# Three engines share the first rows, relation tables are made in the second layer, and edge pairs start at the fifth tile

## The chip, the cores and the metric

The kernel runs on one core of a Trainium2 chip. The time is the device time of one execution in microseconds (us). Engines are named as the profile names them: PE is the matrix engine (PEld its weight loads), DVE the vector engine, ACT the scalar engine, POOL the GpSimd engine, SP the engine that here only issues DMAs. 

## The reference

A graph of 3,125 nodes with 256 features, 53,125 directed edges sorted by destination (self loops among them). Four blocks, each added to the running x; every block begins with a layer norm without weights.

```python
x = x + gcn3(layernorm(x))      # three graph layers, gelu after the first two
x = x + experts8(layernorm(x))  # 8 dense experts, softmax routing, batch norm, relu
x = x + relgnn(layernorm(x))    # 16 relations, gated messages, segment sum, relu
x = x + top2ffn(layernorm(x))   # top-2 of 8 experts, gelu, final layer norm
# one graph layer:
h = x @ W
msg = h[src] * (dinv[src] * dinv[dst])[:, None]   # dinv = (in-degree + 1) ** -0.5
out = segment_sum(msg, dst, n) + b
```

The change touches only what happens before and inside the three graph layers.

## The kernel before, in words

**Tiles and strips.** Nodes lie in 25 tiles of 128. A graph layer is a dense product: an adjacency matrix of edge counts (sources by destinations, bf16) times the rows. The destinations are cut into seven strips of 4, 4, 4, 4, 3, 3, 3 tiles. A strip's counts lie in `counts[c % 2]`, a buffer of 25 x 552 bf16 per partition. There are 21 turns (three layers of seven strips). `dense_tile(n, i)` (L665) issues six matmuls for tile i of turn n: the rows are held as three bf16 parts (hi, mid, lo) of two halves each. Layer 1 counts the edges while it multiplies; layers 2 and 3 load the stored counts by DMA.

**Counting.** Edges come in 416 groups of 128, two groups make a pair, two pairs a quad. The strips have 18, 19, 19, 19, 15, 16 and 12 quads. For each pair POOL makes a one-hot of sources (L503), ACT a second one in two steps (L1016, L1019), DVE a one-hot of destination keys (`key_columns`, L1380), PE multiplies them (L644, L646), and DVE adds the result into the strip (`add_pair`, L1390). Four buffers hold one-hots. Strip 0 is counted before anything is multiplied. In turn n of layer 1 (n below 6) the pairs of strip n+1 stand between the dense tiles, one quad per tile, from tile 6 on. `dense_begin` waits until every pair of its own strip is added. The strip's buffer has to be zero first (`zero`, L495, five POOL memsets of 128 x 2760), then `begin_counts` (L1373) writes the self loops. `y_products` (L687) multiplies the last turn's sum with the layer's weights, in tile 3 of each turn.

**Before the first row.** DVE turns the edge list into columns, waits for PE and then makes, for 52 groups of 1,024 destinations, a one-hot of the low 7 bits (128 values) and one of the high part (25 values), L1238 and L1240; PE multiplies them (L616) into a histogram of in-degrees, 128 by 25. After the last, DVE makes tables: L1270 to L1307 for the counting, L1309 to L1323 for the relation block that runs much later (source indices, `rel_key`, and the places of `held_tab`). Then batch norm parameters, the moments of x (25 x L1331), the degrees, and the flag `plan_ready`. On it DVE makes 25 normalised rows (L1361), ACT the hi part of each (L1027), POOL subtracts it (`less_hi`, L508), ACT makes mid (L1008), POOL lo (`less_mid`, L512). POOL and ACT interleave this with the source one-hots of strip 0, in a written order: one quad, then one `less_hi`, then one `less_mid` of the row before.

There is no planner: each engine runs its own list in the order of the code, and semaphores tie the lists together.

## Time and profile before

| what | value |
|---|---|
| median of three runs | 2397.6 us (2396.34 to 2397.74) |
| the profiled execution | 2397.64 us, its span 2395.8 us |
| PE busy | 2181.6 us (91% of the span) |
| DVE, ACT, POOL busy | 1136.4, 615.7, 815.0 us |
| chain that ended last | PE 82%, DVE 6%, issue 3%, POOL 3%, ACT 2%, DMA 2% |
| granted PE clock, mean | 0.982 of full |

The span is what the hardware profiler saw between the first and the last instruction; 1.8 us of the time lie around it. Busy shares are averages over stages: until about 184 us PE hardly multiplies anything that counts, from about 480 us on it is almost always busy. An idle engine costs nothing unless the chain waits for it.

### The profile page before, as it was taken

What the parts mean: (1) busy time and instruction counts of PE and PEld (TensorE: products, weight loads), DVE (VectorE), ACT (ScalarE), POOL (GpSimd) and SP (SyncE); (2) the same over time, 40 slices, a digit from 0 to 9 for tenths busy, and PEclk for the clock granted to TensorE, in tenths of its full rate; (3) what the DMA queues carried; (4) which work ended last, traced back from release to release, by engine and by line L of the source; (5) the groups of instructions that cost most, each with busy time, mean ns of one, the idle gap of its engine ahead of it and who ended that gap; (6) DMA issues with size and microseconds to landing.
All of it is one profiled execution on the core that took longest, in us unless ns stands there. A gap on an engine that the chain in (4) does not pass through costs nothing.

```text
span 2395.8 us, 31565 instructions
## 1 busy us (share of the span) xinstructions
PE 2181.6 (91%) x10782; PEld 1599.7 (67%) x10829; DVE 1136.4 (47%) x3054; ACT 615.7 (26%) x1129; POOL 815.0 (34%) x984
## 2 busy tenths in 40 slices
PE   4247999999999999999999999699999999997997
PEld 3213445465455546777777778589999999995776
DVE  6985877810000001234343433377767676762122
ACT  0055655611220000223333333301112121102131
POOL 1287888911113000000000000376666666650200
PEclk9998999999999999999999999799999999998999
DMA  4001122123313313000000001233333333311000
GB/s 111 0 1 56 56 81 71 42 77 113 107 42 109 96 56 113 1 1 12 1 12 12 1 25 45 70 111 96 97 96 97 96 97 96 96 52 36 11 22 21
DMA packets 110382, 139.84 MB, mean 58 GB/s; under 512 B 16255, under 2 KB 96072, under 8 KB 110104
## 3 DMA queue, kind: packets, MB, share of 16 engines
q1 hardware_dynamic: 86984, 79.72, 10.6%
q0 software_dynamic: 19968, 57.96, 8.8%
q8 instruction: 88, 1.44, 0.2%
q10 hardware_dynamic: 3280, 0.21, 0.1%
q14 instruction: 62, 0.51, 0.1%
HBM read 110.69 MB, written 27.16 MB: 58 GB/s over the span
## 4 chain that ended last, share of the span: by engine, by line
PE 82%; DVE 6%; issue 3%; POOL 3%; ACT 2%; DMA 2%; DVEq 1%; SPq 0%; PEld 0%; POOLq 0%; PEldq 0%
PE ps L665 22%; PE ps L867 14%; PE ps L884 11%; PE ps L797 7%; PE ps L814 7%; PE ps L837 6%; PE ps L973 4%; PE ps L959 3%; PE ps L687 3%; PE ps L644 2%; DVE hbs L1390 1%; POOL hau L503 1%; PE ps L646 1%; DVEq L1399 1%; DMA hau<-node_table,idx_src 1%
## 5 line engine op out<-in xcount | busy, mean ns | idle before, releaser
L561 POOL DMA_INDIRECT hau<-node_table,idx_src x416 | 396.9, 954 | 953.9 <-issue 851.1
L867 PE MATMUL ps<-hbs,hau 128*128 128x256 f32 x1600 | 405.5, 379 | 0.0
L884 PE MATMUL ps<-hau 128*128 128x192 f32 x1664 | 337.3, 329 | 23.3 <-DVE hau L1557 23.2
L884 PEld LDWEIGHTS ps<-hau 128*128 128x128 f32 x1664 | 292.7, 191 | 46.9 <-issue 18.3
L867 PEld LDWEIGHTS ps<-hbs,hau 128*128 128x128 f32 x1600 | 293.8, 190 | 22.3
L1586 DVE TENSOR_TENSOR hau<-ps,hau 128x384 f32 x416 | 230.9, 555 | 149.7 <-PE ps L884 136.9
L665 PE MATMUL ps<-slot,hau 128*128 128x512 bf16 (+2 forms) x1179 | 246.0, 353 | 3.9 <-DVE slot L1390 2.7
L1541 DVE SCALAR_TENSOR_TENSOR hbs<-ps,rout,hbs 128x256 f32<-128x256 f32 x200 | 88.8, 480 | 307.3 <-PE ps L797 307.3
L1094 ACT ACTIVATE hau<-zero_bf 128x4096 f32<-128x4096 bf16 x25 | 90.2, 3615 | 450.9 <-PE ps L867 450.9
L1128 ACT ACTIVATE slot<-ps,bn_t,bn_s 128x640 f32<-128x640 f32 x160 | 141.1, 884 | 251.5 <-PE ps L814 133.2
L503 POOL TENSOR_SCALAR hau<-iota_w,hau 128x128 bf16<-128x128 f32 x236 | 175.7, 751 | 82.1 <-PE ps L646 48.4
L665 PE MATMUL ps<-hbs,hau 128*128 128x384 bf16 (+1 forms) x888 | 185.3, 351 | 2.6 <-DVE hbs L1390 2.2
L665 PEld LDWEIGHTS ps<-slot,hau 128*128 128x128 bf16 x1200 | 116.5, 98 | 103.7 <-issue 3.9
L797 PE MATMUL ps<-hau,slot 128*128 128x256 f32 x800 | 179.6, 380 | 1.0 <-ACT slot L1128 1.0
L837 PE MATMUL ps<-slot,hbs 128*128 128x320 f32 (+1 forms) x640 | 175.6, 427 | 3.9 <-ACT slot L1128 3.9
L1411 DVE COPY xs<-ps 128x512 f32<-128x512 f32 (+1 forms) x21 | 13.3, 632 | 331.7 <-PE ps L674 331.7
L797 PEld LDWEIGHTS ps<-hau,slot 128*128 128x128 f32 x800 | 151.6, 190 | 24.6 <-ACT slot L1128 1.4
L1557 DVE TENSOR_SCALAR hau<-iota_spot,rel_key,value 128x192 f32<-128x192 f32 x416 | 165.2, 398 | 0.0
L837 PEld LDWEIGHTS ps<-slot,hbs 128*128 128x128 f32 x640 | 119.1, 190 | 47.5 <-ACT slot L1128 5.8
L644 PE MATMUL ps<-hau 128*128 128x500 bf16 x236 | 98.4, 417 | 48.7 <-DVE hau L1380 23.5
L665 PEld LDWEIGHTS ps<-hbs,hau 128*128 128x128 bf16 x900 | 86.8, 97 | 74.1 <-ACT xs L1039 1.5
L1380 DVE TENSOR_TENSOR hau<-hau 128x600 bf16<-128x600 f16 x236 | 130.7, 559 | 0.2
(273 smaller groups left out, 2657.2 us busy)
## 6 DMA issues: line engine op xcount, KB each, us to landing
slot<-counts SPq DMA_DIRECT2D x4, 3200.0 KB, 12.4
hbs<-counts SPq DMA_DIRECT2D x3, 3200.0 KB, 12.2
hau<-node_table,idx_src POOLq DMA_INDIRECT x416, 2.8
counts<-slot SPq DMA_DIRECT2D x2, 3200.0 KB, 11.5
counts<-hbs SPq DMA_DIRECT2D x2, 3200.0 KB, 11.3
...
```

The costliest lines, as they stand in the source:

```text
L503: g.tensor_scalar(src1h[:, m % KBUF, 0, :], iota_w[:, :], srctab[:, t:t + 1], None, ALU.is_equal).then_inc(src_1h, 1)
L561: g.indirect_dma_start(out=ring[:, q % SLOTS, t % 4, :], out_offset=None, in_=node_table[:, :], in_offset=bass.IndirectOffsetOnAxis(ap=idx ...
L644: pe.matmul(both, src1h[:, m % KBUF, 0, :], key1h[:, m % KBUF, :, :, 0].rearrange("p t w -> p (t w)"), start=True, stop=False, skip_group_ ...
L665: mm = pe.matmul(s_bank(n, h)[:, 0:CN[c]], h_in[l][:, t, q, h * P:(h + 1) * P], counts[n % 2][:, t, QW:QW + CN[c]], start=(i == 0 and q == 0),
L797: mm = pe.matmul(y_at(u), h2[:, h, u * P:(u + 1) * P], wc[:, e, h, :], start=(h == 0), stop=(h == 1))
L814: mm = pe.matmul(ps[:, 2 * m + n, 0:streamed(c, n)], wa[:, e, h, m * P:(m + 1) * P], mix_xs(c)[:, h, n * NH:n * NH + streamed(c, n)], star ...
L837: mm = pe.matmul(ps[:, 2 * m + n, 0:streamed(c, n)], wb[:, e, h, m * P:(m + 1) * P], h1[:, h, n * NH:n * NH + streamed(c, n)], start=(h == ...
L867: mm = pe.matmul(ps[:, 4 + tile % 2, 0:D], sums[:, h * RELS + r, p0:p0 + P], rw[h][:, r, :], start=(i == 0), stop=(i == HALVES * RELS - 1))
L884: mm = pe.matmul(ps[:, t % 4, h * MW:(h + 1) * MW], ring[:, q % SLOTS, t % 4, h * P:(h + 1) * P], spots[:, t % MBUF, :], start=True, stop= ...
L1128: act.activation(h[:, m, :].rearrange("p (n w) -> p n w", n=2), ps[:, 2 * m:2 * m + 2, 0:NH], ACT.Relu, bias=bn_t[:, layer, col:col + 1], ...
L1557: v.tensor_scalar(spots[:, t % MBUF, :], iota_spot[:, :], rel_key[:, t:t + 1], value[:, t:t + 1], ALU.is_equal, ALU.mult).then_inc(spot_ma ...
L1586: v.tensor_tensor(window, ps[:, t % 4, 0:HALVES * MW].rearrange("p (a d) -> p a d", d=WIN), window, ALU.add).then_inc(sub_done, 1)
```

## The change

The histogram splits a destination at 6 bits instead of 7, so the one-hots are 64 and 50 wide; PE folds the 64 x 50 result back into 128 x 25 with two small matmuls, after DVE has copied it. The transposes of the batch norm parameters move behind the histogram on PE. The two first zeroings of the count buffers move from POOL to ACT. In the first rows, the subtraction of hi moves from POOL to DVE, ACT makes all hi parts before the first mid part, and POOL keeps only the lo parts. The relation tables are made on DVE in turn 8 (layer 2), except `relc`, `rel_key` and a copy of the base row, which stay early. Pairs start at tile 4 of a turn and `y_products` stands in tile 1. In the diff, lines with only "..." stand for lines left out (semaphore names and the branch for general graphs among them).

```diff
+LOW = P // 2
-    lo1h = slot0[:, 3072:4096].bitcast(BF16).rearrange("p (s w j) -> p s w j", s=2, j=GE)
-    hi1h = slot0[:, 4096:4296].bitcast(BF16).rearrange("p (s w j) -> p s w j", s=2, j=GE)
+    lo1h = slot0[:, 3072:3584].bitcast(BF16).rearrange("p (s w j) -> p s w j", s=2, j=GE)
+    hi1h = slot0[:, 3584:3984].bitcast(BF16).rearrange("p (s w j) -> p s w j", s=2, j=GE)
+    upper = slot1[0:LOW, 6560:6688]
+    deg_64 = slot1[0:LOW, 6688:6738]
+        g.affine_select(out=upper[:, :], in_=ones[0:LOW, :], compare_op=ALU.is_equal, fill=0.0,
+                        base=LOW, pattern=[[-1, P]], channel_multiplier=1)
...
         def zero(c):
-            if c == 0:
-                g.wait_ge(edges_tr, 4)
-                g.wait_ge(gspread_mm, 1)
-                g.wait_ge(hist_done, 1)
-            elif c > 1:
-                g.wait_ge(stored[c % 2], 16 * (c // 2))
+            g.wait_ge(stored[c % 2], 16 * (c // 2))
             for i in range(5):
-                if c > 1:
-                    g.wait_ge(dense_fifth, 5 * (c - 2) + i + 1)
-                elif c == 1:
-                    g.wait_ge(lo_done, TILES)
...
 
-        zero(0)
         g.wait_ge(plan_ready, 1)
         for k in range(TILES):
             if k < QN[0]:
                 source_columns(0, k)
-            less_hi(k, first_rows[:, k, :], h_in[0][:, k, :, :])
-            if k:
-                less_mid(k - 1, first_rows[:, k - 1, :], h_in[0][:, k - 1, :, :])
-        less_mid(TILES - 1, first_rows[:, TILES - 1, :], h_in[0][:, TILES - 1, :, :])
-        zero(1)
+            less_mid(k, first_rows[:, k, :], h_in[0][:, k, :, :])
...
                            gspread[0:GROUPS, i, :, :].rearrange("p g j -> p (g j)"), start=True, stop=True)
         mm.then_inc(gspread_mm, 1)
-        pe.wait_ge(ld_bn, 16 * 12)
-        for q in range(2):
-            mm = pe.transpose(ps[:, 7, q * 80:(q + 1) * 80], bnp[:, q, :], ident[0:80, 0:80])
-        mm.then_inc(bn_tr, 1)
-
-        deg = ps[:, 6, 0:TILES]
+        deg = ps[0:LOW, 6, 0:2 * TILES]
         pe.sem_inc(hist_mm, 2)
-        pe.matmul(deg, zero_bf[:, 0:P], zero_bf[:, 0:TILES], start=True, stop=False, skip_group_check=True)
...
                     mm = pe.matmul(deg, lo1h[:, s, :, j], hi1h[:, s, :, j], start=False, stop=False,
                                    skip_group_check=True)
                 mm.then_inc(hist_mm, 1)
-        pe.matmul(deg, zero_bf[:, 0:P], zero_bf[:, 0:TILES], start=False, stop=True,
+        pe.matmul(deg, zero_bf[:, 0:LOW], zero_bf[:, 0:2 * TILES], start=False, stop=True,
                   skip_group_check=True).then_inc(hist_done, 1)
+        pe.wait_ge(ld_bn, 16 * 12)
+        for q in range(2):
+            mm = pe.transpose(ps[:, 7, q * 80:(q + 1) * 80], bnp[:, q, :], ident[0:80, 0:80])
+        mm.then_inc(bn_tr, 1)
+        pe.wait_ge(deg_copied, 1)
+        halves = deg_64[:, :].rearrange("p (t b) -> p t b", b=2)
+        pe.matmul(ps[:, 6, 64:64 + TILES], ident[0:LOW, :], halves[:, :, 0], start=True, stop=False)
+        pe.matmul(ps[:, 6, 64:64 + TILES], upper[:, :], halves[:, :, 1], start=False, stop=True).then_inc(deg_turned, 1)
         pe.wait_ge(deg_most, 1)
-        pe.matmul(ps[0:1, 6, 32:32 + P], deg_top[:, :], ident[:, :], start=True, stop=True).then_inc(deg_tr, 1)
+        pe.matmul(ps[0:1, 6, 128:128 + P], deg_top[:, :], ident[:, :], start=True, stop=True).then_inc(deg_tr, 1)
...
                 for i in range(TILES):
-                    if 6 <= i < 6 + quads:
-                        dense_tile(n, i, True, lambda: pair(n + 1, i - 6, 0))
-                        pair(n + 1, i - 6, 1)
+                    if 4 <= i < 4 + quads:
+                        dense_tile(n, i, True, lambda: pair(n + 1, i - 4, 0))
+                        pair(n + 1, i - 4, 1)
                     else:
                         dense_tile(n, i, True)
-                    if i == 3 and n:
+                    if i == 1 and n:
                         y_products(n - 1)
...
+        act.wait_ge(gspread_mm, 1)
+        act.wait_ge(hist_done, 1)
+
+        def first_zeroes(c):
+            for i in range(5):
+                act.activation(counts[c][:, 5 * i:5 * i + 5, :].rearrange("p t w -> p (t w)"),
+                               zero_bf[:, 0:1].to_broadcast([P, 5 * AW]), ACT.Copy).then_inc(first_zeroed, 1)
+
+        first_zeroes(0)
...
         for k in range(TILES):
             act.wait_ge(first_row, k + 1)
             act.activation(h_in[0][:, k, 0, :], first_rows[:, k, :], ACT.Copy).then_inc(hi_done, 1)
-            if k:
-                mid_part(k - 1, first_rows[:, k - 1, :], h_in[0][:, k - 1, :, :])
-            if k < QN[0]:
+            if k < 2:
                 source_columns(0, k)
-        mid_part(TILES - 1, first_rows[:, TILES - 1, :], h_in[0][:, TILES - 1, :, :])
+        for k in range(TILES):
+            mid_part(k, first_rows[:, k, :], h_in[0][:, k, :, :])
+            if k + 2 < QN[0]:
+                source_columns(0, k + 2)
+        act.wait_ge(lo_done, TILES)
+        first_zeroes(1)
...
-        v.tensor_scalar(tmpci[:, 0, :], tmpci[:, 2, :], P - 1, None, ALU.bitwise_and)
-        once.done(v.tensor_scalar(tmpci[:, 1, :], tmpci[:, 2, :], 7, None, ALU.arith_shift_right))
-        v.tensor_copy(values[:, :, :], iota_w[:, :].unsqueeze(2).to_broadcast([P, P, GE]))
+        v.tensor_scalar(tmpci[:, 0, :], tmpci[:, 2, :], LOW - 1, None, ALU.bitwise_and)
+        once.done(v.tensor_scalar(tmpci[:, 1, :], tmpci[:, 2, :], 6, None, ALU.arith_shift_right))
+        v.tensor_copy(values[:, 0:LOW, :], iota_w[:, 0:LOW].unsqueeze(2).to_broadcast([P, LOW, GE]))
...
-                v.tensor_tensor(lo1h[:, s, :, :], digits[:, 0, n, :].unsqueeze(1).to_broadcast([P, P, GE]),
-                                values[:, :, :], ALU.is_equal)
-                v.tensor_tensor(hi1h[:, s, :, :], digits[:, 1, n, :].unsqueeze(1).to_broadcast([P, TILES, GE]),
-                                values[:, 0:TILES, :], ALU.is_equal).then_inc(hist_1h, 1)
+                v.tensor_tensor(lo1h[:, s, :, :], digits[:, 0, n, :].unsqueeze(1).to_broadcast([P, LOW, GE]),
+                                values[:, 0:LOW, :], ALU.is_equal)
+                v.tensor_tensor(hi1h[:, s, :, :], digits[:, 1, n, :].unsqueeze(1).to_broadcast([P, 2 * TILES, GE]),
+                                values[:, 0:2 * TILES, :], ALU.is_equal).then_inc(hist_1h, 1)
...
-        v.tensor_copy(idx_src[:, :], src_flat)
         once.done(v.tensor_copy(relc[:, :].rearrange("p (g j) -> p g j", j=GE), column(2)))
-        once.done(v.scalar_tensor_tensor(out=rel_key[:, :], in0=relc[:, :], scalar=float(WIN), in1=dst_flat,
-                                         op0=ALU.mult, op1=ALU.add))
-        v.tensor_tensor(rel_key[:, :], rel_key[:, :], base_t, ALU.subtract)
...
         v.wait_ge(bn_tr, 1)
         once.done(v.tensor_copy(bnc[:, :, :, :].rearrange("p q n e -> p (q n e)"), ps[:, 7, 0:160]))
         v.tensor_scalar(bn_s[:, :, :], bnc[:, :, 4, :], BN_EPS, None, ALU.add).then_inc(bn_var, 1)
 
+        v.wait_ge(hist_done, 1)
+        v.tensor_copy(deg_64[:, :], ps[0:LOW, 6, 0:2 * TILES]).then_inc(deg_copied, 1)
...
+        v.wait_ge(deg_turned, 1)
+        once.done(v.tensor_scalar(dinv[:, :], ps[:, 6, 64:64 + TILES], 1.0, None, ALU.add))
...
-        for k in range(TILES):
-            v.tensor_scalar(first_rows[:, k, :], x_res[:, k, :], mean0[:, k:k + 1], rstd0[:, k:k + 1],
-                            ALU.subtract, ALU.mult).then_inc(first_row, 1)
+        for k in range(TILES + 2):
+            if k < TILES:
+                v.tensor_scalar(first_rows[:, k, :], x_res[:, k, :], mean0[:, k:k + 1], rstd0[:, k:k + 1],
+                                ALU.subtract, ALU.mult).then_inc(first_row, 1)
+            if k >= 2:
+                v.wait_ge(hi_done, k - 1)
+                v.tensor_tensor(first_rows[:, k - 2, :], first_rows[:, k - 2, :], h_in[0][:, k - 2, 0, :],
+                                ALU.subtract).then_inc(r1_done, 1)
...
-            v.wait_ge(zeroed, 5 * (c + 1))
+            v.wait_ge(first_zeroed, 5 * min(c + 1, 2))
+            if c > 1:
+                v.wait_ge(zeroed, 5 * (c - 1))
...
+        held_base = held_tab[:, :].bitcast(F32)
+        place, other = value[0:1, :], idx_src[0:1, :].bitcast(F32)
+        v.tensor_copy(held_base, base_t[0:1, :])
+        once.done(v.scalar_tensor_tensor(out=rel_key[:, :], in0=relc[:, :], scalar=float(WIN), in1=dst_flat,
+                                         op0=ALU.mult, op1=ALU.add))
+        v.tensor_tensor(rel_key[:, :], rel_key[:, :], base_t, ALU.subtract)
+
+        def edge_tables(steps):
+            steps.done(v.tensor_scalar(place, held_base, float(HELD * P), -float(HELD * P), ALU.is_ge, ALU.mult))
+            for i in range(2, TILES // HELD + 1):
+                steps.done(v.tensor_scalar(other, held_base, float(i * HELD * P), -float(HELD * P), ALU.is_ge,
+                                           ALU.mult))
+                steps.done(v.tensor_tensor(place, place, other, ALU.add))
+            steps.done(v.tensor_tensor(place, place, held_base, ALU.add))
+            v.tensor_scalar(held_tab[:, :], place, 0.0, float(HELD * P), ALU.max, ALU.min)
+            steps.done(v.tensor_copy(idx_src[:, :], src_flat))
...
+                if n == STRIPS + 1:
+                    edge_tables(tables)
```

**DVE behind the flag.** The engine is DVE, the place is behind `plan_ready`; `hbs` holds the first rows, `hau` their hi parts, and L1373 of before is L1379 now, L1380 is L1386. Before:

```order
L1361 TENSOR_SCALAR hbs<-hbs,mean,rstd 128x256 x25
L1364 TENSOR_LOAD npass
L1364 ISA x2
L1456 COMPARE_AND_BRANCH
L1373 COPY slot<-hau 128x128 x4
```

Now, from the last rows on:

```order
L1361 TENSOR_SCALAR hbs<-hbs,mean,rstd 128x256
L1365 TENSOR_TENSOR hbs<-hbs,hau 128x256 x3
L1368 TENSOR_LOAD npass
L1368 ISA x2
L1464 COPY held_tab<-hbs 1x416
L1465 SCALAR_TENSOR_TENSOR rel_key<-relc,dstc 128x416
L1467 TENSOR_TENSOR rel_key<-rel_key,hbs 128x416
L1480 COMPARE_AND_BRANCH
L1379 COPY slot<-hau 128x128 x4
```

The 25 subtractions (L1365) now stand between the rows, and three table instructions ahead of the self loops of strip 0.

**POOL in strip 0.** The engine is POOL, from its last constants to the second quad; L503 is L504 now and L512 is L513. Before:

```order
L481 MEMSET hau 128x2000
L495 MEMSET slot 128x2760 x5
L503 TENSOR_SCALAR hau<-iota_w,hau 128x128 x2
L508 TENSOR_TENSOR hbs<-hbs,hau 128x256
L503 TENSOR_SCALAR hau<-iota_w,hau 128x128 x2
L508 TENSOR_TENSOR hbs<-hbs,hau 128x256
L512 TENSOR_TENSOR hau<-hbs,hau 128x256
```

Now:

```order
L490 MEMSET hau 128x2000
L504 TENSOR_SCALAR hau<-iota_w,hau 128x128 x2
L513 TENSOR_TENSOR hau<-hbs,hau 128x256
L504 TENSOR_SCALAR hau<-iota_w,hau 128x128 x2
L513 TENSOR_TENSOR hau<-hbs,hau 128x256
```

The five memsets and the `less_hi` are gone; a quad is followed by one subtraction instead of two.

**PE between two turns.** The engine is PE, at the end of turn 0 and the start of turn 1; L665 is L664 now, L687 is L686, L674 is L673 and L644 is L643. Before:

```order
L665 MATMUL ps<-slot,hau 128x512 x3
L644 MATMUL ps<-hau 128x500
L646 ISA
L646 MATMUL ps<-hau 128x25x12
L674 MATMUL ps<-zero_bf 128x2
L665 MATMUL ps<-hbs,hau 128x512 x24
L687 MATMUL ps<-hau,xs 128x256 x8
L665 MATMUL ps<-hbs,hau 128x512 x15
```

Now:

```order
L643 MATMUL ps<-hau 128x500
L645 ISA
L645 MATMUL ps<-hau 128x25x12
L664 MATMUL ps<-slot,hau 128x512 x12
L673 MATMUL ps<-zero_bf 128x2
L664 MATMUL ps<-hbs,hau 128x512 x12
L686 MATMUL ps<-hau,xs 128x256 x8
L664 MATMUL ps<-hbs,hau 128x512 x15
```

Two tiles (12 matmuls) now stand between the last pair and the next turn, and two fewer ahead of `y_products`.

## Rows read from the trace of the kernel before

**Rows 1.** Busy time by stage, all engines (windows); the first row names the columns
```profile
core 0: us, PE busy (x) PEld busy (x) DVE busy (x) ACT busy (x) POOL busy (x), PEclk, DMA share, GB/s
124.00:184.00 60.00, 30.61 (x72) 7.32 (x72) 51.60 (x103) 35.90 (x111) 52.96 (x72) 1.00 0.00 1
184.00:206.00 22.00, 10.10 (x38) 4.19 (x39) 1.51 (x7) 6.85 (x20) 21.94 (x23) 0.83 0.44 150
480.00:958.00 478.00, 472.17 (x2516) 264.01 (x2542) 41.23 (x95) 58.89 (x145) 57.61 (x88) 1.00 0.29 89
```

**Rows 2.** PE ahead of the histogram (timeline: start, us, instruction, [idle before])
```profile
24.12 3.10 PE L601 MATMUL ps<-slot,ones 52*128 52x416 f32 x4
31.72 0.53 PE L606 MATMUL ps<-ident,hbs 80*128 80x80 f32 x2 [4.50 <-DMA br<-in_L_ffn_br]
```

**Rows 3.** DVE groups, 31.5 to 77.6 us (busy, mean ns | idle before <-releaser)
```profile
L1238 DVE TENSOR_TENSOR slot<-slot 128x1024 bf16<-128x1024 bf16 x52 | 36.0, 692 | 14.6 <-PEq L610 11.8
L1240 DVE TENSOR_TENSOR slot<-slot 128x200 bf16<-128x200 bf16 x52 | 13.3, 256 | 0.0
```

**Rows 4.** One histogram group's weight loads on PE (timeline)
```profile
33.62 0.58 PEld L616 LDWEIGHTS ps<-slot 128*128 128x128 bf16 x8 [0.21 <-DVE slot L1240]
```

**Rows 5.** Conversions on DVE ahead of the histogram and behind it, and POOL's memset (timeline)
```profile
17.81 0.38 DVE L1228 CAST hbs<-dstc 128x416 int32<-128x416 f32 x1
...
78.58 2.40 POOL L495 MEMSET slot<- 128x2760 bf16 x1 [66.59 <-PE ps L619]
78.69 2.52 DVE L1273 CAST hbs<-src_f 128x416 int32<-128x416 f32 x1
...
91.39 0.36 DVE L1286 CAST hbs<-hbs 128x416 f32<-128x416 int32 x1
```

**Rows 6.** DVE's relation tables, from their first to what follows them (timeline)
```profile
100.45 0.38 DVE L1309 CAST idx_src<-src_f 128x416 int32<-128x416 f32 x1
...
101.36 0.59 DVE L1311 SCALAR_TENSOR_TENSOR rel_key<-relc,dstc 128x416 f32<-128x416 f32 x1
...
110.88 0.30 DVE L1326 COPY bnc<-ps 128x160 f32<-128x160 f32 x1
```

**Rows 7.** DVE's first rows and first keys behind the flag (timeline)
```profile
124.23 9.48 DVE L1361 TENSOR_SCALAR hbs<-hbs,mean,rstd 128x256 f32<-128x256 f32 x25 [0.16 <-DVE npass L1358]
...
134.15 1.23 DVE L1380 TENSOR_TENSOR hau<-hau 128x600 bf16<-128x600 f16 x3
```

**Rows 8.** POOL in one quad of strip 0 (timeline)
```profile
154.28 1.70 POOL L503 TENSOR_SCALAR hau<-iota_w,hau 128x128 bf16<-128x128 f32 x2
155.95 0.66 POOL L508 TENSOR_TENSOR hbs<-hbs,hau 128x256 f32<-128x256 f32 x1
...
157.22 0.81 POOL L503 TENSOR_SCALAR hau<-iota_w,hau 128x128 bf16<-128x128 f32 x1
```

**Rows 9.** POOL in one quad of strip 2 (timeline)
```profile
265.85 1.70 POOL L503 TENSOR_SCALAR hau<-iota_w,hau 128x128 bf16<-128x128 f32 x2
267.51 0.67 POOL L508 TENSOR_TENSOR hau<-hau,hbs 128x256 f32<-128x256 f32 x1
268.16 0.81 POOL L503 TENSOR_SCALAR hau<-iota_w,hau 128x128 bf16<-128x128 f32 x1
```

**Rows 10.** ACT writing zeros elsewhere (page: costliest groups)
```profile
L1094 ACT ACTIVATE hau<-zero_bf 128x4096 f32<-128x4096 bf16 x25 | 90.2, 3615 | 450.9 <-PE ps L867 450.9
```

**Rows 11.** PE's dense tiles and where it waits in turns 0 to 2 (timeline)
```profile
184.69 10.10 PE L665 MATMUL ps<-slot,hau 128*128 128x512 bf16 x38 [1.44 <-DVE slot L1390]
206.23 0.58 PE L644 MATMUL ps<-hau 128*128 128x500 bf16 x1 [11.45 <-DVE hau L1380]
...
247.80 5.36 PE L665 MATMUL ps<-hbs,hau 128*128 128x512 bf16 x24 [0.88 <-DVE hbs L1390]
...
301.01 5.12 PE L665 MATMUL ps<-slot,hau 128*128 128x512 bf16 x23 [1.28 <-DVE slot L1390]
```

**Rows 12.** DVE's first self loops of strip 1 (timeline)
```profile
204.68 0.69 DVE L1373 COPY hbs<-hau 128x128 bf16<-128x128 bf16 x4 [20.45 <-POOL hbs L495]
```

More of the change, by code:

```diff
@@ L299, in _build @@
     cleared = sem("cleared")
+    first_zeroed = sem("first_zeroed")
+    deg_copied, deg_turned = sem("deg_copied"), sem("deg_turned")
+    table_steps = sem("table_steps")
     row_added = sem("row_added")
@@ L603, in _ @@
         mm.then_inc(gspread_mm, 1)
-        pe.wait_ge(ld_bn, 16 * 12)
-        for q in range(2):
-            mm = pe.transpose(ps[:, 7, q * 80:(q + 1) * 80], bnp[:, q, :], ident[0:80, 0:80])
-        mm.then_inc(bn_tr, 1)
-        deg = ps[:, 6, 0:TILES]
+        deg = ps[0:LOW, 6, 0:2 * TILES]
         pe.sem_inc(hist_mm, 2)
-        pe.matmul(deg, zero_bf[:, 0:P], zero_bf[:, 0:TILES], start=True, stop=False, skip_group_check=True)
+        pe.matmul(deg, zero_bf[:, 0:LOW], zero_bf[:, 0:2 * TILES], start=True, stop=False, skip_group_check=True)
         with pe.Fori(0, GROUPS // 2) as i:
@@ L1341, in _ @@
         v.wait_ge(hist_done, 1)
-        once.done(v.tensor_scalar(dinv[:, :], ps[:, 6, 0:TILES], 1.0, None, ALU.add))
+        v.wait_ge(deg_turned, 1)
+        once.done(v.tensor_scalar(dinv[:, :], ps[:, 6, 64:64 + TILES], 1.0, None, ALU.add))
         v.tensor_reduce(deg_top[:, :], dinv[:, :], AX_X, ALU.max).then_inc(deg_most, 1)
@@ L1352, in _ @@
         v.wait_ge(deg_tr, 1)
-        once.done(v.tensor_reduce(npass_f[0:1, 3:4], ps[0:1, 6, 32:32 + P], AX_X, ALU.max))
+        once.done(v.tensor_reduce(npass_f[0:1, 3:4], ps[0:1, 6, 128:128 + P], AX_X, ALU.max))
         once.done(v.tensor_scalar(npass_f[0:1, 3:4], npass_f[0:1, 3:4], 256.5, None, ALU.is_lt))
@@ L1484, in only_own @@
                     v.sem_inc(added, 1)
+            tables = Steps(v, table_steps)
+            edge_tables(tables)
             only_own(0)
```

11 lines of the change are left out of this document (2 added, 9 removed).

## The prediction

> **What bounds the kernel now.** Read the windows by stage first [rows 1]. From 480 to 958 us PE is busy 472.17 of 478 us: nothing the other engines do less of helps there, and the stages behind it are not touched. From 124 to 184 us DVE and POOL are busy 51.60 and 52.96 of 60 us and PE waits for them; from 184 to 206 us POOL alone is busy 21.94 of 22 us. So the first 206 us are set by DVE, then POOL, and PE's own work decides only behind them. Then read the timeline of DVE: a line through the histogram, the tables, the moments and the first rows, with one long wait at its head [rows 2, 3]. Then POOL's timeline in a quad of strip 0 [rows 8] beside one of strip 2 [rows 9], and last PE's waits in turns 0 to 2 [rows 11]. I count the shift of three moments: the flag (first row at 124.23 us [rows 7]), the first dense matmul (184.69) and the start of turn 1 (247.80) [rows 11].
>
> **To the flag.** (a) PE's transposes waited 4.50 us for the batch norm DMA, and DVE's first one-hot stood behind them: its wait of 11.8 us ends by PE's sequencer [rows 2, 3]. They go behind the histogram, which can now start when L601 ends, 24.12 + 3.10 = 27.2 us: **-4.5**. The transposes' result is read 50 us later, so their own 0.5 us is covered.
> (b) Histogram. 1,024 elements take 692 ns, 200 take 256 ns [rows 3], so an element costs (692 - 256)/824 = 0.53 ns and an instruction 0.15 us. 512 and 400 elements make 421 + 362 = 783 ns for 948: 165 ns less in each of 52 groups, 8.6 us. PE follows with 0.58 us for eight weight loads of 128 columns and products of 25 columns [rows 4]; the products double to 50. PE could reach 0.58 plus 8 x 25 columns at 1.2 GHz (0.17), 0.75 us, about DVE's own 0.71 (45.7 us/52 less 0.165). Bounds: -8.6, and -1.5 if latencies bring a group to 0.85. I take **-7.2**, near DVE's side, as the weight loads are also half as wide.
> (c) Behind the histogram POOL's memsets begin at 78.58, and a conversion on DVE that took 0.38 us at 17.81 takes 2.52; the eight instructions from 78.69 to 91.39 take 12.7 us [rows 5]. At 0.38 each they take 3.0. The memsets go to ACT, POOL is idle there: **-9.7** (bounds -7 to -10, some of the eight being small).
> (d) The relation tables take 110.88 - 100.45 = 10.43 us [rows 6]; `relc` stays (as long as L1311, 0.6), a copy of the degrees comes (0.3): **-9.5**.
> ACT's own zeroing of strip 0: a zero fill of 4,096 elements takes 3615 ns [rows 10], 0.88 ns an element, so 2,760 take 2.44 us and five 12. It runs from about 66 to 78 us, while DVE makes tables until about 80; the batch norm root behind it is wanted only after the moments. Cost 0; without this cover up to 12 us.
> Sum to the flag: -30.9, the first row at about 93.3 us.
>
> **From the flag to the first dense matmul.** (e) 25 subtractions join DVE. None of this shape stands on DVE in the rows; 416 elements of two inputs take 0.59 [rows 6], by size 256 take 0.36, and POOL's own 0.66 [rows 8] is the other end: +9.1 (to +16.5; not below +5, the fixed part alone). At the start DVE also waits for ACT, which makes quads 0 and 1 between the first hi parts: 8 activations of 35.90/111 = 0.32 [rows 1] less DVE's own work, 1.5. **+10.6**. (f) `rel_key` and the copy stand ahead of the self loops now, 0.59 + 0.59 + 0.38: **+1.6**. Pairs wait behind both, since keys are made after them.
> (g) A quad of strip 0 costs POOL 157.22 - 154.28 = 2.94 us: two one-hots in 1.70 and two subtractions of 0.66 [rows 8]. Without one of them POOL does exactly what it does in strip 2, where a quad takes 268.16 - 265.85 = 2.31 with the same DVE work [rows 9]. Quads 2 to 17 start once pairs flow, 15 steps: **-9.5**. ACT's new order does not bind: a mid part and four activations are 1.6 us.
> The next rule speaks against (g). The row first: in [rows 9] two one-hots and a subtraction of POOL fit into 2.31 us, while DVE makes two keys and two additions beside them. The Trainium skill, "SBUF — State Buffer", section "SBUF: two separate sides", says that a DVE operation with two SBUF inputs and a GpSimd operation that reads SBUF exclude each other for the whole instruction. By it in full, a quad is POOL's three pieces of at least 0.66 [rows 8] and two keys of 1.23/3 = 0.41 [rows 7], 2.8 us, and most of (g) vanishes. The measured 2.31 has these operations in it, so I keep it; the rule's case is rival 1.
> Sum: +2.7, the first dense matmul 28.2 us earlier.
>
> **Turn 0.** (h) In before, the first pair of strip 1 comes 206.23 - 184.69 = 21.5 us after the first dense matmul, held by memsets that end at 204.68 [rows 11, 12]. Now POOL has eight lo parts of 0.66 left behind its last one-hot, which ends some 2 us ahead of the turn, so they end about 3 us into it; then ACT fills five pieces back to back, 11.9 us; then 1.5 us to the pair as before (204.68 to 206.23): 16.4, **-5.1**. PE has four tiles for this wait instead of six. Granted clock there is 0.83 in the mean [rows 1]: part at 1.2 GHz after PE stood still; that repeats, hidden in the wait. The two tiles saved up are multiplied behind the last pair: 12 x 5.36/24 [rows 11] = **+2.6**, and cover DVE's last additions, for which turn 1 waited 0.88 us: **-0.9**. (i) Turns 2 and 3 waited 1.28 us each for the same (301.01, and one more that reads the same): **-2.5**. Turns 4 to 6 have fewer quads than tiles and had no such wait. In turn 2 the pairs now come 2.6 us sooner after the turn's start; POOL's memset starts as much sooner, so I count 0, and up to +2.6 each for three turns if not.
> **Later.** (j) The tables, 9.8 us, fall to DVE in turn 8. DVE is busy 41.23 us of 478 there [rows 1]; the next thing queued behind them is its evacuation at the turn's end. 0; uncovered +9.8. SP gains no wait.
>
> **Sum.** -30.9 + 2.7 - 3.4 - 2.5 = -34.1. The profiled execution took 2397.64 us (span 2395.8 and 1.84 around it), as the median. 2397.6 - 34.1 = 2363.5; rounded to **2363**.
>
> **Rivals.**
> 1. POOL and DVE exclude each other (the SBUF rule above as a mechanism of this kernel): quads of 3 x 0.66 + 2 x 0.41 = 2.8 us, 15 x 0.49 = +7.4: 2371. For it: 0.38 against 2.52 us [rows 5]. Against: [rows 9].
> 2. The histogram becomes PE's: 0.85 us a group, +5.7: 2369. For it: 0.58 against DVE's 0.71. Against: narrower weights.
> 3. Strip 0 is faster: POOL, with nothing but one-hots and one subtraction in strip 0, leaves 2.0 us a quad, 15 x 0.31 = -4.7: 2358. Against: [rows 9].
> 4. Turns 1 to 3 start their pairs too early and wait for zeroed buffers; (h) and (i) are lost: +5.9: 2369.
> 5. Slower than before: a ring. POOL's lo part waits for ACT's mid part, which stands behind ACT's next one-hots, which wait for a pair of PE, which waits for POOL's one-hot. If the ring lets one quad through at a time, a quad costs 1.70 (POOL) + about 1.05 (PE) + 1.6 (ACT) + 0.66 = 5.0 us, 15 x (5.0 - 2.31) = +40: 2403. It decides from 4.6 us a quad. Against it: four buffers, so ACT waits for a pair three back, and the ring turns once in three pairs, about 2 us a quad.
>
> **Chances.** Forecast 0.66 (its own range 2356 to 2369), rival 1 0.12, rival 2 0.07, rival 3 0.09, rival 4 0.03, rival 5 0.03. To hold eight in ten with the ends of (b), (c), (e), 2352 to 2373. A measurement of this kernel tells 0.2%, 5 us, from no change. All but rival 5 are faster by more: 0.96; same 0.02, slower 0.02.
>
> **What will show it.** DVE's first one-hot at 27 us and 52 groups in 38; conversions of 0.38 us behind; the first row at 93; DVE's rows and subtractions in 20 us; quads of 2.3 us on POOL; dense matmuls from 156; no wait ahead of turns 1 to 3; DVE's tables between turns 8 and 9 with PE going on. Wrong if quads stay near 2.8, if ACT's fills take far over 2.4 us each, or if a key waits for them.

## The result, and the profile after

The changed kernel takes 2379.6 us (median of four runs, 2377.69 to 2382.11), the kernel before 2397.2 in the same session: a ratio of 0.9925, interval 0.9913 to 0.9937, so 17.6 us or 0.75% faster. Timed once more in a later session it took 2377.3 us (2377.16 to 2379.96), ratio 0.9914 (0.9897 to 0.993). The prediction was 2363 with a range of 2352 to 2373. All ratios here are against the kernel before, timed in the same session. The sign was right and the size was wrong: about half of the gain did not come.

| moment | before | predicted shift | after | measured shift |
|---|---|---|---|---|
| first normalised row (the flag) | 124.23 | -30.9 | 108.33 | -15.9 |
| first dense matmul | 184.69 | -28.2 | 170.87 | -13.8 |
| end of turn 0 | 246.75 | -30.7 | 230.25 | -16.5 |
| end of turn 19 | 929.06 | -34.1 | 908.93 | -20.1 |
| end of turn 20 | 953.10 | -34.1 | 935.97 | -17.1 |
| end of span | 2395.8 | -34.1 | 2380.4 | -15.4 |

The table says where to look: 15 us are lost ahead of the flag, everything between the flag and turn 19 goes as predicted (-4.2 us against -3.2), and 3 us are lost in turn 20. Behind turn 20, where nothing was changed, the two profiled executions differ by 1.7 us more (1442.7 us to the end before, 1444.4 after). The changed kernel took 1442.5 there in a later execution and the other kernels below up to 1445.7, so the 1.7 us are within the scatter of that stretch.

First the histogram, in the timelines of PE and DVE of the changed kernel (start, us, engine, line, [idle before <-releaser]); these rows answer [rows 2 to 4]:

```profile
24.77 3.10 PE L597 MATMUL ps<-slot,ones 52*128 52x416 f32 x4
27.80 0.25 PE L602 MATMUL ps<-zero_bf 128*64 128x50 bf16 x1
27.87 5.33 PE L607 MATMUL ps<-slot 128*64 128x50 bf16 x40
...
23.50 0.42 DVE L1249 TENSOR_TENSOR slot<-slot 128x512 bf16<-128x512 bf16 x1 [3.40 <-PEq L601]
...
29.17 0.42 DVE L1249 TENSOR_TENSOR slot<-slot 128x512 bf16<-128x512 bf16 x1 [4.35 <-PE ps L607]
...
31.26 0.42 DVE L1249 TENSOR_TENSOR slot<-slot 128x512 bf16<-128x512 bf16 x1 [0.44 <-PE ps L607]
...
81.13 0.58 DVE L1281 COPY hbs<-ps 128x416 f32<-128x416 f32 x1
```

Three groups of it, from 25 to 82 us (busy, mean ns | idle before <-releaser):

```profile
L607 PEld LDWEIGHTS ps<-slot 128*64 128x64 bf16 x415 | 51.6, 214 | 2.8
L1249 DVE TENSOR_TENSOR slot<-slot 128x512 bf16<-128x512 bf16 x50 | 21.3, 425 | 21.3 <-PE ps L607 21.3
L1251 DVE TENSOR_TENSOR slot<-slot 128x400 bf16<-128x400 bf16 x50 | 18.0, 360 | 0.0
```

DVE starts early and its one-hots are as short as predicted, 0.42 and 0.36 us. But it now waits for PE ahead of every group, 21.3 us in all, and the profile shows no gap on PE. The single instructions of the trace give PE's pace: from the start of one product to the start of the next it is 0.120 us in the median, and before it was 0.063. (The 0.58 us of [rows 4] for eight loads is the length of that row, 0.073 for each load.) Two groups, 16 loads with their products, take 31.26 - 29.17 = 2.09 us. The histogram runs from 27.8 to 81.1, 53.3 us; before it took 45.7.

Behind it, what was to shrink did. DVE's timeline again; the first row answers the 2.52 us of [rows 5], the last, the copy `relc`, stands where the relation tables stood [rows 6], and the batch norm copy follows it at 94.85:

```profile
82.25 0.38 DVE L1284 CAST hbs<-src_f 128x416 int32<-128x416 f32 x1
...
85.55 0.59 DVE L1298 SCALAR_TENSOR_TENSOR hbs<-hbs,dstc 128x416 f32<-128x416 f32 x1
...
94.22 0.59 DVE L1320 COPY relc<-ps 128x416 f32<-128x416 f32 x1
```

Then turn 0, in the timelines of ACT and PE; it answers [rows 11, 12]:

```profile
173.81 12.07 ACT L1003 ACTIVATE hbs<-zero_bf 128x2760 bf16<-128x2760 bf16 x5 [4.99 <-POOL hau L513]
...
170.87 8.46 PE L664 MATMUL ps<-slot,hau 128*128 128x512 bf16 x27 [1.00 <-DVE slot L1396]
187.17 0.58 PE L643 MATMUL ps<-hau 128*128 128x500 bf16 x1 [7.84 <-ACT hau L1027]
```

The first pair of strip 1 stands 16.3 us behind the first dense matmul (before: 21.5). It waits for ACT's one-hot, and that for the five fills ahead of it.

Last, turn 20. PE of before:

```profile
929.09 3.32 PE L665 MATMUL ps<-slot,hau 128*128 128x310 bf16 x24
933.84 2.83 PE L687 MATMUL ps<-hau,xs 128*128 128x256 f32 x12 [1.43 <-issue]
```

and PE and DVE of the changed kernel:

```profile
908.96 1.74 PE L664 MATMUL ps<-slot,hau 128*128 128x310 bf16 x12
913.70 4.24 PE L686 MATMUL ps<-hau,xs 128*128 128x256 f32 x12 [3.00 <-issue]
...
911.43 1.70 DVE L1276 TENSOR_SCALAR rows<-hbs,mean,rstd 128x256 f32<-128x256 f32 x5
913.05 0.55 DVE L1417 COPY xs<-ps 128x384 f32<-128x384 f32 x1
```

`y_products` of the last turn now stands two tiles earlier, but what it multiplies, DVE's copy `xs` of the sum of turn 19, is not ready earlier: DVE makes moments and five rows of the next block first. So PE runs dry 3.0 us instead of 1.43, and behind the longer wait the products took 4.24 us instead of 2.83.

### The profile page after: what moved, and what is told of

Its sections match the earlier page's. It is cut to its first block, busy times and chain, and to the rows that moved or that the text cites. A ratio compares the mean times of both kernels' runs of the same rounds, so it can differ in the third digit from the quotient of the medians.

```text
span 2380.4 us, 31630 instructions
## 1 busy us (share of the span) xinstructions
PE 2206.5 (93%) x10833; PEld 1623.2 (68%) x10833; DVE 1126.3 (47%) x3081; ACT 641.7 (27%) x1139; POOL 770.1 (32%) x950
## 4 chain that ended last, share of the span: by engine, by line
PE 86%; DVE 4%; ACT 4%; issue 2%; DMA 2%; POOL 1%; DVEq 0%; SPq 0%; POOLq 0%; ACTq 0%
PE ps L664 23%; PE ps L866 14%; PE ps L883 11%; PE ps L813 7%; PE ps L796 7%; PE ps L836 6%; PE ps L972 4%; PE ps L958 3%; PE ps L686 3%; PE ps L607 2%; PE ps L643 2%; PE ps L645 1%; ACT hau L1024 1%; DMA hbs<-in_edge_weight 1%; DMA hau<-node_table,idx_src 1%
## 5 line engine op out<-in xcount | busy, mean ns | idle before, releaser
L664 PE MATMUL ps<-slot,hau 128*128 128x512 bf16 (+2 forms) x1200 | 250.3, 355 | 1.0 <-DVE slot L1396 1.0
L504 POOL TENSOR_SCALAR hau<-iota_w,hau 128x128 bf16<-128x128 f32 x236 | 167.9, 718 | 149.6 <-DVEq L1358 96.1
L664 PE MATMUL ps<-hbs,hau 128*128 128x512 bf16 (+1 forms) x900 | 187.4, 352 | 0.0
L664 PEld LDWEIGHTS ps<-slot,hau 128*128 128x128 bf16 x1200 | 116.6, 98 | 102.6 <-issue 4.8
L643 PE MATMUL ps<-hau 128*128 128x500 bf16 x236 | 98.3, 417 | 48.5 <-DVE hau L1386 23.2
L664 PEld LDWEIGHTS ps<-hbs,hau 128*128 128x128 bf16 x900 | 86.8, 97 | 70.7
L1386 DVE TENSOR_TENSOR hau<-hau 128x600 bf16<-128x600 f16 x236 | 126.2, 540 | 0.2
## 6 DMA issues: line engine op xcount, KB each, us to landing
slot<-counts SPq DMA_DIRECT2D x4, 3200.0 KB, 12.9
counts<-hbs SPq DMA_DIRECT2D x2, 3200.0 KB, 11.8
hbs<-counts SPq DMA_DIRECT2D x2, 2400.0 KB, 10.6
```

The costliest lines, as they stand in the source:

```text
L504: g.tensor_scalar(src1h[:, m % KBUF, 0, :], iota_w[:, :], srctab[:, t:t + 1], None, ALU.is_equal).then_inc(src_1h, 1)
L643: pe.matmul(both, src1h[:, m % KBUF, 0, :], key1h[:, m % KBUF, :, :, 0].rearrange("p t w -> p (t w)"), start=True, stop=False, skip_group_ ...
L664: mm = pe.matmul(s_bank(n, h)[:, 0:CN[c]], h_in[l][:, t, q, h * P:(h + 1) * P], counts[n % 2][:, t, QW:QW + CN[c]], start=(i == 0 and q == 0),
```

## The experiments

**Which part of the histogram's new shape costs.** Three kernels, with the same start. The first keeps the 64 by 50 split and pads the loaded side with zeros to 128 columns:

```diff
-    lo1h = slot0[:, 3072:3584]
+    lo1h = slot0[:, 3072:4096]
...
+        g.memset(lo1h[:, :, LOW:P, :], 0.0)
...
-        deg = ps[0:LOW, 6, 0:2 * TILES]
+        deg = ps[:, 6, 0:2 * TILES]
```

> The changed kernel, with the low one-hot padded to 128 columns by 64 columns of zeros made once, so that PE loads 128-column weights in the histogram; products stay 50 wide, DVE's instructions stay the same. Theory A (64-column weights load slowly): a group falls from 1.04 us to about 0.75, the 53.3 us of the histogram to 39, the flag comes about 14 us earlier, total about 2364. Rival B (the 50-column products are what costs): a group stays at 1.04 us and the total at about 2378.

Measured: 2373.5 us (2372.1 to 2374.31), ratio 0.9897 (0.988 to 0.9914), flag at 100.64. Three of its groups, from 25 to 82 us:

```profile
L608 PE MATMUL ps<-slot 128*128 128x50 bf16 x416 | 45.2, 278 | 3.5 <-DVE slot L1252 0.5
L608 PEld LDWEIGHTS ps<-slot 128*128 128x128 bf16 x416 | 38.9, 149 | 9.7 <-DVE slot L1252 8.9
L1250 DVE TENSOR_TENSOR slot<-slot 128x512 bf16<-128x512 bf16 x50 | 21.3, 426 | 15.6 <-PE ps L608 13.7
```

Twice as many columns are loaded, and the weight loads are busy 38.9 instead of 51.6 us. Two groups take 1.88 us (DVE's rows at 26.93 and 28.81) instead of 2.09. The wide load is the cheaper one, as the first theory had it. But the histogram takes 47.7 us (25.8 to 73.5), where 39 was expected: well under half of the expected gain. From one product's start to the next it is now 0.097 us, against 0.063 with 25 columns, so the 50 columns of the product cost too.

Eight products of 0.097 us are 0.78 us and DVE's two one-hots 0.79, yet a group takes 0.94. Both engines wait here, DVE 13.7 us for PE and the loads 8.9 us for DVE. DVE may fill one of the two one-hot buffers only after PE has multiplied its last contents, so each buffer goes round between the engines:

```profile
40.08 0.43 DVE L1250 TENSOR_TENSOR slot<-slot 128x512 bf16<-128x512 bf16 x1 [0.39 <-PE ps L608]
...
40.84 1.52 PEld L608 LDWEIGHTS ps<-slot 128*128 128x128 bf16 x16 [0.36 <-DVE slot L1252]
...
41.96 0.42 DVE L1250 TENSOR_TENSOR slot<-slot 128x512 bf16<-128x512 bf16 x1 [0.40 <-PE ps L608]
```

From DVE's first one-hot to PE's first load it is 0.76 us, from there to DVE's next one-hot in the same buffer 1.12, and the round of 1.88 us makes two groups, one in each buffer. The kernel before has 0.92 + 0.84 = 1.76 us (41.51, 42.43 and 43.27), the changed kernel 0.75 + 1.34 = 2.09 (40.62, 41.37 and 42.71). In all three a group's time is half of the sum of both engines' parts, and not the slower one. A third buffer would test this and was not run.

The second keeps the load at 64 columns and multiplies 25 of the 50 columns; half of the degrees are left out:

```diff
-                    mm = pe.matmul(deg, lo1h[:, s, :, j], hi1h[:, s, :, j], start=False, stop=False,
+                    mm = pe.matmul(ps[0:LOW, 6, 0:TILES], lo1h[:, s, :, j], hi1h[:, s, 0:TILES, j], start=False, stop=False,
```

> The changed kernel with 64-column weights and only the first 25 of the 50 columns multiplied (the degrees of half of the blocks are left out, so the output is not the reference's). Theory A: a group stays near 1.0 us, as eight weight loads of 64 columns set it (at least 0.9). Rival B: it falls to about 0.7 us, with the number of columns multiplied.

Measured: 2378.6 us in one run; two of its groups:

```profile
L607 PE MATMUL ps<-slot 128*64 128x25 bf16 x416 | 53.3, 280 | 0.0
L607 PEld LDWEIGHTS ps<-slot 128*64 128x64 bf16 x416 | 51.9, 214 | 1.3
```

Half the product columns change next to nothing: the load is 214 ns in the mean as in the changed kernel, the products start 0.120 us apart as there, and two groups take 2.05 us. With 64 columns loaded the width of the product does not count.

The third puts the old histogram (128 by 25) back into the changed kernel, without the fold:

```diff
-            v.tensor_scalar(tmpci[:, 0, :], tmpci[:, 2, :], LOW - 1, None, ALU.bitwise_and)
+            v.tensor_scalar(tmpci[:, 0, :], tmpci[:, 2, :], P - 1, None, ALU.bitwise_and)
...
-        v.tensor_copy(deg_64[:, :], ps[0:LOW, 6, 0:2 * TILES]).then_inc(deg_copied, 1)
...
-        v.wait_ge(deg_turned, 1)
```

> The changed kernel with the histogram of the kernel before (128 by 25, 7 bits), all else kept. Theory A and rival B both: a group of 0.88 us, histogram 45.7 us, flag 7.7 us earlier than in the changed kernel, total about 2371. If the histogram is not the cause of the missing gain, the total stays at 2379.

Measured: 2370.8 us (2370.23 to 2373.91), ratio 0.9891 (0.9874 to 0.9907), flag at 97.59; a group takes 0.88 us again, with DVE's one-hots at 0.69 and 0.26 us. Its histogram runs from 25.8 to 70.6 us, that of the changed kernel began at 27.8; with these 2.0 us taken off, this one part of the change costs 108.33 - 97.59 - 2.0 = 8.7 us at the flag. Against the two medians of the changed kernel, both from other sessions, it is 6.6 and 8.8. The four shapes in one table: the median time on PE from the start of one product, with its load, to the start of the next, at a granted clock of 1.00 in all four:

| columns loaded | product 25 wide | product 50 wide |
|---|---|---|
| 128 | 0.063 us | 0.097 us |
| 64 | 0.120 us | 0.120 us |

They are read from the single instructions of each histogram: before, the padded kernel, the one with 25 of 50 columns, and the changed one.

The Trainium skill has a rule that bears on this: "TensorE: Matmul & The Clock Gate", section "Weight-path perf modes — Fast Weight Load (FWL) and DoubleRow", says that the compiler turns the fast load on when the number of weights is 128 and the type isn't FP32, and that it is about twice as fast. By that rule going from 128 to 64 columns gives it up, and the trace agrees in direction: 0.120 us with 64 columns against 0.063 with 128 beside the same product. In size it goes further: half the columns at half the speed would make the loads equal, and a load with its product took 1.9 times as long. The rule spoke for the prediction's rival 2. That the fast load is what was lost is not shown; the runs show the price by width.

**The last turn.** In the changed kernel, `y_products` of turn 20 alone moves to tile 7:

```diff
-                    if i == 1 and n:
+                    if i == (7 if n == TURNS - 1 else 1) and n:
```

> The changed kernel with the layer products of the last of the 21 turns in tile 7 instead of tile 1. Theory C (DVE evacuates late there, behind the moments and five rows of the next stage, and PE waits 3.0 us and then multiplies at half clock): both go, the last turn is 4.4 us shorter, total 4 us under the changed kernel. Rival D (the 3 us of that turn are spent wherever the products stand): no difference within 1 us.

Measured: 2375.3 us (2374.76 to 2375.71), ratio 0.9906 (0.9889 to 0.9922). PE in its turn 20:

```profile
907.47 6.48 PE L664 MATMUL ps<-slot,hau 128*128 128x310 bf16 x48
913.79 2.75 PE L686 MATMUL ps<-hau,xs 128*128 128x256 f32 x12
```

No wait and full speed: the turn takes 22.4 us instead of 27.0, also less than the 24.0 of before. The median lies 2 to 4 us under those of the changed kernel, and the intervals of the ratios overlap, so the time alone would not show it.

**Both together.** The old histogram and the late products in one kernel:

> The changed kernel with the histogram of before (7 bits, 128 by 25) and the weight products of turn 20 in tile 7. Own theory: the two losses are separate, one ahead of the flag and one in turn 20, so their gains add: the histogram alone gave 2370.8, the late products alone a last turn shorter by 4.7 us (22.4 instead of 27.0). The flag at about 97.6 us, the last turn 22 to 23 us, 2370.8 less 4 = about 2367 (2364 to 2369). Rival (the late products only move the wait into the next stage, and their 4 us in the median were scatter of the runs): 2370 to 2371.

Measured: 2368.7 us (2366.86 to 2370.06), ratio 0.9875 (0.9858 to 0.9891); flag at 97.96, last turn 899.65 to 922.03, 22.4 us. By the traces the two gains stand side by side, as the own theory had it. The median lies 2 us below the histogram's alone instead of 4, between the theory (2367) and the rival (2370 to 2371), and the intervals of the two ratios overlap: on the time alone they can't be told apart. One reason for the 2 us is in the histogram version's own trace: its turn 20 took 25.6 us, not 27.0, so 3.2 us were there to be gained and not 4.7.

**The sharing of the first rows.** The same version, with the first rows shared as before the change: POOL subtracts hi again, ACT makes mid between two hi, DVE only rows.

```diff
-            less_mid(k, first_rows[:, k, :], h_in[0][:, k, :, :])
+            less_hi(k, first_rows[:, k, :], h_in[0][:, k, :, :])
+            if k:
+                less_mid(k - 1, first_rows[:, k - 1, :], h_in[0][:, k - 1, :, :])
...
```

> The version of the run above, with the first rows shared as before: POOL subtracts the hi parts, ACT makes a mid part between two hi parts, DVE makes rows alone; zeroing and tables stay as in the change. It tests steps (e) and (g). Prediction's theory: DVE's part gets 10.6 us shorter and strip 0's quads go from 2.31 to 2.94 us, 9.5 us over 15 quads; the turn 0 wait is longer or not by POOL's lo parts, so the sharing is worth nothing at the first dense matmul: first dense matmul 1 us earlier than in the run above, end within 2 us of it. Rival (the quads are what counts, since the 18 us of DVE's rows run beside POOL's first quads anyway): first dense matmul 7 to 9 us later, end about 8 us later. Second rival (POOL's subtraction of the last hi parts delays the lo parts and so ACT's zero fills of strip 1): first dense matmul the same, first pair of strip 1 some 3 us later, the end too.

Measured: 2370.9 us (2370.07 to 2371.44), ratio 0.9883 (0.9867 to 0.99). PE of it, and ACT:

```profile
160.28 8.58 PE L663 MATMUL ps<-slot,hau 128*128 128x512 bf16 x27 [1.04 <-DVE slot L1388]
182.22 0.58 PE L642 MATMUL ps<-hau 128*128 128x500 bf16 x1 [13.35 <-ACT hau L1026]
...
168.85 12.07 ACT L1002 ACTIVATE hbs<-zero_bf 128x2760 bf16<-128x2760 bf16 x5 [0.84 <-POOL hau L513]
```

and of the version with the sharing:

```profile
162.26 7.70 PE L660 MATMUL ps<-slot,hau 128*128 128x512 bf16 x27 [0.87 <-DVE slot L1390]
178.60 0.57 PE L639 MATMUL ps<-hau 128*128 128x500 bf16 x1 [8.64 <-ACT hau L1023]
...
165.23 12.08 ACT L999 ACTIVATE hbs<-zero_bf 128x2760 bf16<-128x2760 bf16 x5 [5.04 <-POOL hau L513]
```

Without the sharing the first dense matmul comes 2 us *earlier* (2.8 us counted from the flag, 98.81 against 97.96) and yet the end comes about 2 us later. POOL has two subtractions to make for each of the last rows instead of one, so the lo parts end 3.6 us later, so ACT's fills begin 3.6 us later (168.85 against 165.23), and the first pair of strip 1 too. The own theory had the first dense matmul right (1 us earlier expected, 2 measured) and the rival's 7 to 9 us didn't come; what decided was the second rival, the first pair some 3 us later (3.6 measured).

The sizes of (e) and (g) come out in these two traces. With the sharing POOL's quad 2 starts 25.0 us behind the flag, without it 12.9; its quads 2 to 17 then take 2.4 us each instead of 3.0. So the sharing pays about 12 us at the start, for DVE's longer list and ACT's new order (10.6 predicted), and gets 9.6 back in strip 0 (9.5 predicted): by itself it is a small loss at the first dense matmul. What it buys is the earlier start of turn 0's fills.

**The pairs two tiles earlier, alone.** In the kernel before:

```diff
-                    if 6 <= i < 6 + quads:
+                    if 4 <= i < 4 + quads:
...
-                    if i == 3 and n:
+                    if i == 1 and n:
```

> The kernel before with one part of the change alone: pairs start at tile 4 of a turn instead of tile 6, and the weight products stand in tile 1 instead of tile 3. Own theory: the waits of 0.88, 1.28 and 1.28 us ahead of turns 1 to 3 go (-3.4); turn 0 still waits for the same memsets, and the tiles saved come behind the last pair (+2.6, two tiles of 12 matmuls); turn 20 waits for the sum of turn 19 behind the moments (+3.0): sum +2, 2397 to 2401. Rival (the loss of 3 us in turn 20 comes from something else of the change, the tables or the zeroing): turn 20 stays at 24 us instead of 27, sum -1, 2394 to 2397.

Measured: 2399.1 us (2396.82 to 2401.21, ten runs), ratio 1.0003 (0.9994 to 1.0013): no difference beyond 0.13%. From the flag (122.99) to the end of turn 0 (247.63) it takes 124.6 us, 2.1 more than before; turns 1 to 19 are 3.5 us shorter in the sum, turn 20 is 1.6 longer. In the changed kernel the same part stands beside a shorter wait in turn 0; how much of the gain there is its own was not measured. The longer wait in turn 20 is shown to come from it:

```profile
926.43 1.74 PE L665 MATMUL ps<-slot,hau 128*128 128x310 bf16 x12
931.18 2.83 PE L687 MATMUL ps<-hau,xs 128*128 128x256 f32 x12 [3.01 <-issue]
```

Here the products took 2.83 us behind the same 3.01 us of wait. So of the 3.0 us that the changed kernel lost in turn 20, 1.6 are the longer wait and 1.4 the slower products behind it.

**Strip 0's zeroing on POOL again**, in the changed kernel (five POOL memsets behind the histogram; ACT fills only strip 1):

> The changed kernel, with the five zeroings of strip 0 on POOL again, behind the histogram. It tests step (c), that POOL's memsets are what slows DVE's conversions. Own theory: the conversion behind the histogram takes 2.5 us again instead of 0.38, the small table instructions behind it 12 to 13 us instead of 3.3, and the flag comes 9 to 10 us later (118 instead of 108.3); time about 2389. Rival (ACT's zeroing had its own price in DVE's or ACT's later work, so that giving it back to POOL costs less): flag 4 to 7 us later, about 2385.

Measured: 2393.9 us in one run, flag at 117.63, 9.3 us later. DVE's timeline:

```profile
81.53 0.38 DVE L1288 CAST hbs<-src_f 128x416 int32<-128x416 f32 x1
81.95 2.62 DVE L1289 TENSOR_SCALAR hbs<-hbs 128x416 int32<-128x416 int32 x1
```

POOL's memsets begin at 81.93: the conversion ahead of them takes 0.38 us, the next 2.62. The slow conversions come with POOL's memsets and go with them. Its histogram began 0.7 us earlier than that of the changed kernel (27.1 against 27.8), so at an equal start the flag is 10.0 us later. Own theory held at the flag. The single time is 5 us above the 2389 expected, which went by the changed kernel's median; beside the changed kernel's own profiled execution (2382.1) it is 11.8 us: 9.0 at the end of turn 19 (917.96 against 908.93), 1.5 in turn 20 (28.5 us, its products 5.46), 1.3 behind it.

**The relation tables ahead of the flag again**, in the changed kernel:

> The changed kernel with the relation tables made ahead of the flag, where the kernel before had them, instead of in turn 8. It tests steps (d) and (j). Own theory: the flag comes 9.8 us later (118 instead of 108.3) and nothing comes back in turn 8, since they were hidden there: the time 2387 to 2392. Rival (the tables in turn 8 cost something there): flag 9.8 later, but the distance from the end of turn 7 to the end of turn 9 is shorter by over 0.5 us.

Measured: 2387.2 us in one run. The flag stands at 116.58, 9.8 us later than in the run of the changed kernel beside it (106.75), 10.2 at an equal start of the histogram (25.9 against 26.2); 1.4 us come back by the end of turn 0, since `rel_key` and the copy of the base go along. At the end of turn 19 8.4 us are left. The two profiled times are only 7.3 apart, as the changed kernel's products in turn 20 were the slow ones (below). The turn in which the tables stand in the changed kernel (DVE's rows from 523.55 on) takes 22.37 us there (518.75 to 541.12) and 22.37 here (525.31 to 547.68), without them: in that place they cost nothing.

**What sets turn 0.** In the version of both (old histogram, late products), POOL zeroes two of strip 1's five pieces:

```diff
+        g.wait_ge(lo_done, TILES)
+        for i in (3, 4):
+            g.memset(counts[1][:, 5 * i:5 * i + 5, :], 0.0).then_inc(zeroed, 1)
...
-            for i in range(5):
+            for i in range(5 if c == 0 else 3):
                 act.activation(counts[c][:, 5 * i:5 * i + 5, :].rearrange("p t w -> p (t w)"),
...
```

> The version with the old histogram and the late products of turn 20, and in it the zeroing of strip 1 shared: ACT fills three pieces, POOL, which is idle from 167.5 us on there, the other two. It tests what sets the first pair of strip 1 in turn 0. Own theory (ACT's five fills of 12.08 us, 165.23 to 177.3, set it; the tiles that PE multiplies meanwhile hide only a part): ACT ends 4.8 us earlier, the first pair stands at about 173.8 instead of 178.6 us, PE waits 3.9 us instead of 8.64, end of turn 0 at about 216.1 instead of 220.9, the time 2368.7 less 4.8 = 2364 (2361 to 2366). Rival (the time between the fills and the pair is filled by something else, POOL's one-hots behind its two fills, or POOL's fills take over 3 us beside ACT's): first pair at 176 or later, 2366 to 2369.

Measured: **2362.7 us** (2361.41 to 2363.37), ratio 0.9854 (0.9837 to 0.987), the fastest of all. ACT, POOL and PE:

```profile
164.92 7.29 ACT L1002 ACTIVATE hbs<-zero_bf 128x2760 bf16<-128x2760 bf16 x3 [5.03 <-POOL hau L513]
...
164.94 4.74 POOL L522 MEMSET hbs<- 128x2760 bf16 x2
...
173.50 0.58 PE L642 MATMUL ps<-hau 128*128 128x500 bf16 x1 [3.56 <-ACT hau L1026]
```

The first pair stands at 173.50 instead of 178.60, PE waits 3.56 us instead of 8.64, and the median falls by 6 us. POOL, which had nothing to do there, fills a piece in 2.37 us beside ACT's 2.43. ACT's fills were the end of the chain in turn 0.

**The changed kernel once more**, beside the last two:

> The changed kernel itself once more, timed beside the two versions above on one chip. Its four runs so far stood at two levels, 2377.7 and 2382. Own theory: the two levels are what the matrix engine's clock does after the wait of 3 us in turn 20 (products of 2.83, 4.24 or 5.46 us behind the same wait in three kernels), so the median may fall anywhere from 2376 to 2383 with a spread of 4 us. Rival (the levels are those of the start, of when the first edge lists land): products behind the wait the same 4.24 us and the histogram's start at another time.

Measured: 2379.96, 2377.43, 2377.16 and 2377.25 us. The profiled execution is the first, the slow one, and its products in turn 20 read

```profile
911.83 5.46 PE L686 MATMUL ps<-hau,xs 128*128 128x256 f32 x12 [3.01 <-issue]
```

5.46 against 2.83 us is 2.6 us, and 2379.96 is 2.7 above the other three. That fits the own theory; the three faster executions have no trace, so it is not shown. It isn't the whole of the first session's scatter either: there the profiled run, at 2382.1, had products of 4.24 us and began its histogram at 27.80, some 1.6 us later than this one.

## Why the prediction was wrong, step by step

- **(a) The start.** Right: the transposes are out of the way. The histogram begins at 27.8, predicted 27.2.
- **(b) The histogram: the step that failed.** I took -7.2 us for it, "near DVE's side, as the weight loads are also half as wide". Measured 53.3 us for 38.5 predicted and 45.7 before: +7.6, a miss of 14.8 us, nearly all of the error. The price of PE was wrong: the step took the 0.58 us for eight loads of 128 columns as an upper bound for 64. With 64 columns products start 0.120 us apart whatever their width, 0.96 a group, where before they started 0.063 apart. The product's term was wrong too: 25 more columns were to cost 0.17 us a group at 1.2 GHz, a level that no row of the histogram has (granted clock 1.00), and they cost 8 x 0.034 = 0.27 behind 128-column loads and nothing behind 64. And the overlap was wrong: the step compared the two engines and let the slower one set the group, 0.71 or 0.75 us, where the traces show a round of each buffer through both, half of 0.75 + 1.34 us. DVE's part of the round did shrink, by 0.17 us, as the step had it; PE's part grew by 0.50. Rival 2, the histogram as PE's, was the nearest, with too small a price (0.85 instead of 1.03 us a group, 53.3/52), and its counter-argument, "narrower weights", was the very thing that made it come true.
- **(c) Conversions without POOL's memsets.** Right: eight instructions in 3.3 us (predicted 3.0), and giving the memsets back costs 9.3 us at the flag, 10.0 at an equal start (predicted 9.7). ACT's five fills, 82.60 to 94.69, were covered, if later than supposed.
- **(d), (j) Tables.** Right: 9.8 to 10.2 us at the flag for what moved (10.43 less the 0.6 of `relc` predicted), nothing in turn 8.
- **(e), (f), (g) First rows and strip 0.** 62.5 us from the flag to the first dense matmul, predicted 63.2. DVE's pair of a row and a subtraction took 0.66 us, its first waits for ACT 0.76 and 0.82, quads 2.3 us. Rival 1's quads of 2.8 us did not come, and POOL's subtraction had a median of 0.67 us, as before; whether DVE and POOL held each other up inside these 2.3 us is not shown. But the sharing was weighed at the wrong moment, as the rows-of-before version shows: at the first dense matmul it loses 2 to 3 us, and what it buys is 3.6 us for ACT's fills.
- **(h) Turn 0.** Right: 16.3 us to the first pair, predicted 16.4 (fills begin 2.9 us into the turn, predicted 3, and last 12.07; the step used 11.9, its own 2.44 a piece make 12.2); the turn 2.7 us shorter, predicted 2.5.
- **(i) Turns 1 to 3.** -3.7 us, predicted -3.4 (with the 0.88 that the prediction lists under (h)).
- **Not in the prediction: turn 20.** +3.0 us. The prediction named `y_products` in tile 1 as part of the change and priced its cover only for turns in which DVE's evacuation comes first. In the last turn DVE works on the next block ahead of it. The trace of before already had 1.43 us of wait in the same place, and it was not read.

The sum with what was measured: -34.1 predicted, +0.6 start, +14.8 histogram, -0.4 the rest of the way to the flag, -0.6 strip 0, -0.4 turns 0 to 19, +3.0 turn 20 = -17.1, the shift at the end of turn 20. The range failed because both bounds of (b) let PE load 64 columns at no more than the price of 128.
